# Starting a cross-attention stage one slot earlier inside the drain of the causal stage before it

### Which function is being tuned?

```python
# part 1: causal attention, squared softplus in place of exp
scores = jnp.einsum('bhqd,bhkd->bhqk', q, k) * hs ** (-0.5)
p = jax.nn.softplus(scores)
p = p * p
p = p * causal
attn = p / (jnp.sum(p, axis=-1, keepdims=True) + 1e-09)
out = jnp.einsum('bhqk,bhkd->bhqd', attn, v)
...
# part 2: cross attention, q from x, k and v from ctx_1024, rotary q and k, softmax
attn = jax.nn.softmax(dots, axis=-1)
...
x = _layernorm(x + _L0_attn_ref(x, L0_attn_w_qkv, L0_attn_w_proj, L0_attn_b_proj), axis=-1)
x = _layernorm(x + _L0_xattn_ref(x, ctx_1024, mask_BxS2_bf1, L0_xattn_Wq, L0_xattn_Wkv, L0_xattn_Wout), axis=-1)
x = _layernorm(x + _L0_ffn_ref(...), axis=-1)
# then latent attention, a second cross attention, and a quantised feed-forward, in the same manner
```

### Which lines change?

Slot 0 of the first cross stage comes one slot earlier in the drain of the causal stage, on all four compute engines. On GpSimd, TensorE and ScalarE it now stands after drain slot 1 and not after drain slot 2; on VectorE after drain slot 0 and not after drain slot 1. The later cross slots move with it. No instruction is added or dropped; the second pair of attention stages is left as it was.

```diff
         two_stages(nc, m, ctx, (s1, s2), small_attention(nc, m, w1, "causal", s1, {}),
-                   small_attention(nc, m, w2, "cross", s2, before), lead=(2, 2, 2, 1), loads=loads)
+                   small_attention(nc, m, w2, "cross", s2, before), lead=(1, 1, 1, 0), loads=loads)
```

### What does the profiler show before the change?

One profiled execution on the slowest core, in us unless ns is written; L12 is line 12 of the kernel. 1 busy time (PEld: TensorE's weight loads), 2 busy tenths in 40 slices (PEclk: granted clock), 3 DMA queues, 4 the chain that ended last, 5 costly groups with the idle time before them and its releaser, 6 DMA issues. The chain is left out here.

```text
span 652.6 us, 16200 instructions
## 1 busy us (share of the span) xinstructions
PE 533.4 (82%) x5523; PEld 428.8 (66%) x5530; DVE 438.5 (67%) x1090; ACT 336.7 (52%) x808; POOL 226.7 (35%) x254
## 2 busy tenths in 40 slices
PE   4899988999999785999799999969999987900025
PEld 3777766888887563666588888858888864300025
DVE  2677774677777469445555565557888865689886
ACT  3888882555555431333244544525556555763334
POOL 2666653343442113555400000025544520042400
PEclk9999995999999599899979999979999998965559
DMA  4610000000000000000000000000000000000002
GB/s 135 203 61 12 12 9 12 27 21 21 20 16 2 2 0 2 1 1 1 0 15 15 13 8 21 1 13 26 23 20 24 12 2 1 1 1 0 0 0 64
DMA packets 17853, 13.30 MB, mean 20 GB/s; under 512 B 1617, under 2 KB 17041, under 8 KB 17810
## 3 DMA queue, kind: packets, MB, share of 16 engines
q1 hardware_dynamic: 17810, 12.74, 6.5%
HBM read 8.01 MB, written 1.05 MB: 14 GB/s over the span
## 5 line engine op out<-in xcount | busy, mean ns | idle before, releaser
L341 PE MATMUL bank<-a_mov,a_stat 128*128 128x256 f32 x256 | 68.1, 390 | 0.0
L1197 POOL TENSOR_TENSOR e_hid<-e_gated,e_relu 128x512 f32<-128x512 f32 x32 | 40.6, 1268 | 54.0 <-DVE e_gated L1312 53.9
L520 DVE TENSOR_REDUCE rowmax<-bank 128x8 f32<-128x512 f32 x64 | 44.0, 687 | 16.6 <-PE bank L341 16.6
L341 PEld LDWEIGHTS bank<-a_mov,a_stat 128*128 128x128 f32 x256 | 50.7, 198 | 6.1
L1073 PEld LDWEIGHTS bank<-body_sb,e_hid 128*128 128x128 f32 x288 | 37.6, 195 | 21.5 <-issue 12.9
L139 POOL TENSOR_TENSOR xb<-X,made_bias 128x128 f32<-128x128 f32 x32 | 14.5, 454 | 99.9 <-DVE r L149 89.2
L1174 ACT ACTIVATE e_relu<-bank 128x512 f32<-128x512 f32 x36 | 21.5, 597 | 53.2 <-PE bank L1051 44.1
L434 ACT ACTIVATE vals<-bank 64x128 f32<-64x128 f32 x96 | 26.3, 274 | 42.0 <-PE bank L377 25.5
L254 POOL TENSOR_TENSOR a_stat<-qk,head_sb 128x512 f32<-128x512 f32 x32 | 33.3, 1040 | 37.9 <-ACT qk L424 36.6
L1312 DVE TENSOR_TENSOR e_gated<-e_relu,bank 128x512 f32<-128x512 f32 x32 | 22.0, 686 | 33.6 <-PE bank L1061 21.4
L1073 PE MATMUL bank<-body_sb,e_hid 128*128 128x128 f32 x288 | 39.1, 281 | 2.4 <-DVE r L1284 1.8
(11 more groups left out here) (259 smaller groups left out, 1498.3 us busy)
## 6 DMA issues: line engine op xcount, KB each, us to landing
xs<-X SPq DMA_DIRECT2D x56, 64.0 KB, 1.8
body_sb<-in_body SPq DMA_DIRECT2D x3, 954.0 KB, 5.1
kvT<-in_ctxT SPq DMA_DIRECT2D x32, 64.0 KB, 1.9
out<-X SPq DMA_DIRECT2D x4, 256.0 KB, 2.3
body_sb<-in_body SPq DMA_DIRECT2D x1, 953.5 KB, 5.1
X<-in_x SPq DMA_DIRECT2D x1, 896.0 KB, 6.3
mid_sb<-in_mid SPq DMA_DIRECT2D x1, 448.0 KB, 3.6
head_sb<-in_head SPq DMA_DIRECT2D x1, 424.0 KB, 3.2
```

The costliest lines, as they stand in the source:

```text
L341: mm = nc.tensor.matmul(out[:, 256 * half:256 * half + 256], m.stat[:, par, b, 2 * half:2 * half + 2, :], m.mov[:, par, b, :, :], start=no ...
L520: nc.vector.tensor_reduce(m.rowmax[:, b, :], psS[b][:, :].rearrange("p (x k) -> p x k", k=T), AX.X, ALU.max).then_inc(s[f"max_done{b}"].se ...
L1197: nc.gpsimd.tensor_tensor(m.hid[:, n % DEEP, :], a, m.relu[:, n % DEEP, :], ALU.mult).then_inc(s["hid_ready"], 1)
```

### What were the times without the change?

| what | value |
|---|---|
| device time, median of 3 runs | 655.23 us (653.45 to 656.75) |
| span of the profiled execution, first to last instruction | 652.6 us |
| TensorE matmul busy over the span | 533.4 us (82%) |
| TensorE weight load busy | 428.8 us (66%) |
| VectorE busy | 438.5 us (67%) |
| ScalarE busy | 336.7 us (52%) |
| GpSimd busy | 226.7 us (35%) |
| mean granted TensorE clock | 0.904 of full |

### What was predicted before the run?

Where the change acts, a chain of waits between the engines' fixed instruction orders sets the time, with TensorE at half clock. Sum: 655.2 + 3.4 (later copy) + 1.2 (clock) = 659.8 us, between 656.5 and 665.0.

### What happened to the run time?

Run time went up by 0.69%.

| | kernel before | changed kernel |
|---|---|---|
| device time, median of 20 executions | 654.50 us (653.05 to 659.85) | 658.16 us (655.62 to 667.47) |
| ratio of the comparison, 95% interval | | 1.0069 (1.0051 to 1.0086) |
| the profiled execution's own time | not listed | 657.62 us |
| its span | 652.6 us | 655.8 us |
| its mean granted clock | 0.904 | 0.903 |

The change makes the kernel slower by 0.69%, which is 654.5 x 0.0069 = 4.5 us; the medians lie 3.7 us apart. The ratio leaves out executions more than 1.5% above the fastest of their kernel, so it is not the quotient of the medians.

What follows compares the result with a forecast made beforehand.

Steps and rivals of the forecast that it cites:

- the wait: Cross stage fill: ScalarE's copy of turned cross tile 2 starts at 118.73 us against 115.34, 3.4 us later, not caught up.
- The early start wins nothing: TensorE can turn cross tile 0 about 2.4 us earlier; gain lost at once, tile 1's turn staying near 106 us.
- the late norm of the last causal tile: VectorE starts causal tile 15's norm only after cross slot 1's last subtraction, 116.64 us; residual to rstd takes 1.46 us.
- The last output projection ahead of the first scores: On TensorE the last causal output projection, 0.63 us at half clock, now stands directly ahead of the first cross scores.
- The clock falls again after the wait: TensorE idles in the hole before the copy of turned tile 2; its clock may fall again, estimated at 1.2 us.
- The rival forecast: Cross stage fill: tile 0's earlier start carries through, 2.4 us won, time 652.8 us; chance of faster 0.07.

### Why was the prediction right in its sum and wrong in its parts?

The prediction was 659.8 us against 655.2 us before, 4.6 us or 0.7% slower. Measured were 0.69% (0.51 to 0.86%) and a median of 658.16 us. The direction and the mechanism came out. That the sum met the ratio so closely is luck: its largest term, the wait, was too large, and low clock far behind the stage, which the sum does not contain, made up for it.

- **The early start wins nothing: nearly right.** The forecast was that the turn of cross tile 1 stays where it was, since it waits for the values of tile 0, whose matmuls stand behind the last turn of the causal outputs. That turn started at 107.53 us before and at 107.50 us after. But the trace of the changed kernel runs 0.60 us late before the change acts, at the last square of the causal stage on GpSimd (96.49 and 97.09 us). Counted from that square ScalarE copied turned tile 0 after 6.65 us before and 4.18 us after, and turned tile 1 (108.04 and 108.10 us) after 11.55 and 11.01 us: of 2.5 us won at tile 0, 0.5 us were left at tile 1, where the forecast had none.
- **The main cause is the late norm of the last causal tile: right.** VectorE does the residual, statistics and variance of causal tile 15 after the last subtraction of cross slot 1 (at 115.67 us; it was 106.56 us), ScalarE takes the logarithm and the rstd and only then copies turned cross tile 2, and TensorE idles 1.86 us for the copy. With only VectorE's three steps moved ahead, the copy came 18.30 us after the last causal square and not 20.06 us, and the cross stage, counted from that square to its last copy of a turned tile, took 100.53 us, against 103.73 us in the changed kernel and 101.13 us in the kernel before. With only ScalarE's two orders exchanged it took 101.05 us. With the late norm alone put into the kernel before, the kernel was 0.47% slower. With TensorE kept busy by 13 transposes in the drain behind the stage, the kernel before took 653.46 us, the changed order 656.54 us, and the changed order with the three steps moved 654.63 us. And among executions with the same mean TensorE clock, 0.902 or 0.903, the changed kernel took 657.6 us and the kernel before 654.9 us (medians of 10 and 17).
- **The size of the wait: wrong.** The forecast put the copy 3.4 us later; in the profiled pair it was 1.2 us later, counted from the last causal square (18.85 to 20.06 us). The first reason is the clock, which the forecast carried over from the trace of before: half until 114.7 us. In the changed kernel's trace it was back at full by 112.1 us, and the four groups of matmuls from the first half of the first scores to the second half took 1.45, 0.45, 0.39 and 1.03 us, against 1.91, 0.70, 0.61 and 1.53 us before. The last subtraction ended at 115.75 us, where the forecast had 117.27 us. The chain from there was as forecast, 117.15 - 115.75 = 1.40 us against 1.46 us. The second reason remains where the clock is equal. The kernel before with transposes in the later drain runs the old order up to there, and in its trace the clock was at half from about 1.5 to 15.1 us behind the last causal square, much as it was from about 1.4 to 15.0 us in the changed kernel's. Against that trace the copy was 2.2 us later (17.88 to 20.06 us), not 3.4, and the last subtraction ended 0.1 us earlier (18.76 to 18.66 us), where the forecast had it 0.63 us later; the old order's copy stood 0.9 us ahead of that end, and not 1.3 us, which gives 0.9 + 1.4 - 0.1 = 2.2 us.
- **The last output projection ahead of the first scores: right in its length, not in what it moved.** It took 0.64 us there, against 0.63 us forecast. But from the copy of turned tile 1 to the first matmul of the scores it was 2.32 us before and 2.75 us after, 0.43 us more, and the 0.5 us won at tile 1 outweighed it.
- **The clock falls again after the wait: right in this trace, and not certain.** The clock was at half from about 119.0 to 122.4 us, and behind the copy the stage was 1.4 us longer, against 1.2 us put without a working. It fell there in a second trace of the changed kernel as well (118.0 to 121.4 us), but not in the trace of the changed order with the transposes in the later drain, and not with the late norm alone put into the kernel before, though TensorE idled the same 1.86 us in both.
- **The sum of the parts is not the time.** The stage lost 2.6 us, not 4.6. The forecast said that this is not caught up. In the profiled pair the first gated product of the feed-forward part on VectorE starts at 237.0 and 237.4 us, so by then it was caught up, by the clock: the half-clock stretch behind the stage lasted from 213.7 to 230.7 us in the kernel before and from 217.9 to 228.2 us in the changed one. The spans still end 3.2 us apart. Some 1.5 us of that open where the clock is at half from 549.0 to 552.4 us in the changed kernel alone, and about 1.0 us where the clock was at 0.89 from 636 to 640 us in the kernel before and at 0.50 in the changed one. Over many executions some 2.7 us of the loss stand at equal mean clock, and the rest goes with a lower mean clock: 14 of 32 executions of the changed kernel were in a group near 661.6 us and above, and 10 of 101 of the kernel before in one from 658.6 us up. Why the changed order meets longer half-clock stretches more often stays open; moving the variance brought the stage back, but left 7 of 12 executions at 658.8 us or more. At the same mean clock, 0.905, that kernel and the kernel before took 654.3 and 654.1 us (medians of 4 and 27).

The Trainium skill, "TensorE: Matmul & The Clock Gate", Part 1, says that the window behind the clock is free-running, so that one kernel differs between its runs by the phase at its start. The traces agree with the second half: in two traces of the changed kernel the first half-clock stretch lasted from about 98.5 to 112.1 us and from about 100.9 to 111.2 us.

The rival forecast, that the start of tile 0 carries through and 2.4 us are won, fell with the first point. The changed order with the variance in its right place had a stage 0.6 us shorter than the kernel before in one pair of traces, where the clock returned 3 us later in the kernel before, and an equal one in the pair with the transposes, where the clocks return at nearly the same distance (100.34 and 100.33 us). So of the 2.4 us at most 0.6 us are left to win, and perhaps nothing.

### What carries over to other kernels?

When two pipelined stages are interleaved by whole slots, ask of every engine what the last tile of the old stage still has to do and which step of the new stage it now stands in front of; a norm that passes VectorE, ScalarE and VectorE again can hold back a copy that feeds TensorE, and moving three small instructions repaired here what moving whole slots had broken. And where TensorE's clock changes level in the stretch that is forecast, take the durations at both levels and give the term as a range: the trace of before holds only one draw of when the clock returns. A difference under 1% is to be measured in many executions, and compared among those with the same mean clock as well as over all.

### What did the runs show of the hardware?

- The clock's return is not tied to one point of the program. The first half-clock stretch was 17.1 us long in the kernel before and 13.7 us in an execution that ran the same instructions up to there; in two executions of the changed kernel it was 13.7 and 10.2 us.
- A stretch of half clock behind a stage can last while TensorE is fully busy: from 224 to 244 us it was busy in every microsecond and the clock stayed at 0.50, and from the end mark of the cross stage to the first gated product 7.6 us were lost against the other trace of the same kernel.
- With thirteen transposes in the idle stretches of a drain the clock fell at 221.8 us and not at 213.7 us, and the stretch was 6.8 us and not 17 us long, in one trace each; the medians differ by only about 1 us of 654. With the variance early the clock fell near 214.5 us in spite of them.
- An idle stretch of 1.86 us on TensorE, at the same copy, was followed by a fall of the clock in two of four traces: it fell near 119.0 us in one trace of the changed kernel and near 118.0 us in the other, and stayed at full in the changed order with the later transposes and in the kernel before with the late norm alone.
